# A cross attention's first steps in another order, and a bias row at full height

## The edit

The first two sequences get a norm of their own, in front of the weights' peaks; ScalarE norms sequence 0 there and TensorE turns its rows before it turns the peaks. The other six sequences are normed behind the rounding. The rounding of the value weight is signalled apart from that of the other two. One of the four pairs of value products stays before the scores of sequence 0, three come behind them. `bk_row` has 128 partitions instead of one: zeros, and the row in partition 0; the matmul that adds it reads a 128 x 128 tile of ones. The list of banks follows the new order.

```diff
@@ -1291,7 +1291,7 @@
         bq_col, bk_col = sb("bq_col", [P, DC]), sb("bk_col", [P, DC])
         bv_row = sb("bv_row", [P, D])
         kT, wk_all = sb("kT", [P, DC, KEYS]), sb("wk_all", [P, DC, KEYS])
-        bk_row = sb("bk_row", [1, KEYS])
+        bk_row = sb("bk_row", [P, KEYS])
         v = sb("v", [SK, B, D])
         top, sums, inv = sb("top", [P, TT]), sb("sums", [P, 2, TT]), sb("inv", [P, TT])
         probs = sb("probs", [P, TT, SK])
@@ -1339,7 +1339,8 @@
         w_loaded = [sem("w_loaded0"), sem("w_loaded1")]
         over = AcrossMax(core, ctx, "c_over", 3, 6, 7)
         av_added, back_added = sem("av_added"), sem("back_added")
-        w_round, v_made = sem("w_round"), sem("v_made")
+        w_round, v_made, blank = sem("w_round"), sem("v_made"), sem("blank")
+        v_round, all_normed = sem("v_round"), sem("all_normed")
         pre_full, pre_out, v_full, cols_full, cols_out = (
             sem(n) for n in ("pre_full", "pre_out", "v_full", "cols_full", "cols_out"))
         normed, rows_made, rows_turned, rows_out = (sem(n) for n in ("normed", "rows_made", "rows_turned", "rows_out"))
@@ -1351,8 +1352,8 @@
         outT_full, outT_out, back_full = sem("outT_full"), sem("outT_out"), sem("back_full")
 
 
-        early = ["c0", "c1", "cols", "gw", "wq", "k0", "k1"] + [f"v{i}" for i in range(B // 2)] + ["wk0", "wk1", "bk", "gwT"]
-        early += ["rows00", "rows01", "scores0", "rows10", "rows11"]
+        early = ["c0", "c1", "cols", "rows00", "rows01", "gw", "wq", "k0", "k1", "v0", "wk0", "wk1", "bk", "scores0"]
+        early += [f"v{i}" for i in range(1, B // 2)] + ["gwT", "rows10", "rows11"]
         early_bank = {job: n % EARLY for n, job in enumerate(early)}
         in_order = []
         for b in range(B + GATE_STEPS):
@@ -1481,7 +1482,7 @@
                         for c in range(DC):
                             nc.tensor.matmul(dst, xnT[:, c, t * P:(t + 1) * P], wk_all[:, c, b * SK:(b + 1) * SK],
                                              start=(c == 0), stop=False)
-                        last = nc.tensor.matmul(dst, core.ones_row[:], bk_row[0:1, b * SK:(b + 1) * SK], start=False, stop=True)
+                        last = nc.tensor.matmul(dst, ones[:], bk_row[:, b * SK:(b + 1) * SK], start=False, stop=True)
                     last.then_inc(sc_full, 1)
 
                 def turn_weights(b):
@@ -1582,6 +1583,17 @@
                                                     start=(c == 0), stop=(c == DC - 1))
                     last.then_inc(gates_full, 1)
 
+                def value_rows(i):
+
+                    bank = early_bank[f"v{i}"]
+                    take(f"v{i}")
+                    for j in range(2):
+                        b = 2 * i + j
+                        for c in range(DC):
+                            last = nc.tensor.matmul(ps[0:SK, bank, j * D:(j + 1) * D], cT[:, c, b * SK:(b + 1) * SK], w[:, 2, c, :],
+                                                    start=(c == 0), stop=(c == DC - 1))
+                    last.then_inc(v_full, 1)
+
                 pe.wait_ge(loaded, 16 * 9)
                 for c in range(DC):
                     take(f"c{c}")
@@ -1593,6 +1605,8 @@
                 nc.tensor.transpose(ps[:, early_bank["cols"], 0:B * FC], b1_rows[:], ident[0:B * FC, 0:B * FC])
                 nc.tensor.transpose(ps[:, early_bank["cols"], B * FC:B * (FC + DC)], b2_rows[:],
                                     ident[0:B * DC, 0:B * DC]).then_inc(cols_full, 1)
+                for c in range(DC):
+                    rows(0, c, f"rows0{c}")
                 pe.wait_ge(gw_part, 1)
                 pe.sem_inc(gw_part, -1)
                 take("gw")
@@ -1614,15 +1628,9 @@
                         last = nc.tensor.matmul(ps[:, early_bank[f"k{m}"], :], w[:, 1, c, m * P:(m + 1) * P], cT[:, c, :],
                                                 start=(c == 0), stop=(c == DC - 1))
                     last.then_inc(pre_full, 1)
-                for i in range(B // 2):
-                    bank = early_bank[f"v{i}"]
-                    take(f"v{i}")
-                    for j in range(2):
-                        b = 2 * i + j
-                        for c in range(DC):
-                            last = nc.tensor.matmul(ps[0:SK, bank, j * D:(j + 1) * D], cT[:, c, b * SK:(b + 1) * SK], w[:, 2, c, :],
-                                                    start=(c == 0), stop=(c == DC - 1))
-                    last.then_inc(v_full, 1)
+                pe.wait_ge(v_round, 1)
+                pe.sem_inc(v_round, -1)
+                value_rows(0)
                 pe.wait_ge(pre_out, DC + 1 + DC)
                 for m in range(DC):
                     take(f"wk{m}")
@@ -1635,16 +1643,16 @@
                     last = nc.tensor.matmul(ps[0:1, early_bank["bk"], :], bq_col[:, c:c + 1], kT[:, c, :],
                                             start=(c == 0), stop=(c == DC - 1))
                 last.then_inc(pre_full, 1)
+                pe.wait_ge(pre_out, total[pre_out])
+                scores(0, "scores0")
+                for i in range(1, B // 2):
+                    value_rows(i)
                 pe.wait_ge(gw_round, 1)
                 pe.sem_inc(gw_round, -1)
                 take("gwT")
                 for c in range(DC):
                     last = nc.tensor.transpose(ps[:, early_bank["gwT"], c * E:(c + 1) * E], gw[:, c * P:(c + 1) * P], ident[0:E, 0:E])
                 last.then_inc(gw_turned, 1)
-                for c in range(DC):
-                    rows(0, c, f"rows0{c}")
-                pe.wait_ge(pre_out, total[pre_out])
-                scores(0, "scores0")
                 for c in range(DC):
                     rows(1, c, f"rows1{c}")
                 pe.wait_ge(v_made, B // 2)
@@ -1804,6 +1812,8 @@
                     act.sem_inc(r_turned, -1)
                     nc.scalar.activation(g_rT[:].rearrange("p t c q -> p (t c q)"), ps16(bank), ACT.Copy).then_inc(r_out, 1)
 
+                act.wait_ge(blank, 1)
+                act.sem_inc(blank, -1)
                 act.wait_ge(loaded, 16 * 9)
                 for c in range(DC):
                     early_out(cT[:, c, :], ps[:, early_bank[f"c{c}"], :])
@@ -1812,21 +1822,23 @@
                 cols = early_bank["cols"]
                 nc.scalar.activation(b1_col[:], ps[:, cols, 0:B * FC], ACT.Copy)
                 nc.scalar.activation(b2_col[:], ps[:, cols, B * FC:B * (FC + DC)], ACT.Copy).then_inc(cols_out, 1)
+                act.wait_ge(normed, 1)
+                act.sem_inc(normed, -1)
+                normalise(0)
+                for c in range(DC):
+                    rows_turned_out(c, early_bank[f"rows0{c}"])
                 early_out(wqT[:].rearrange("p c n -> p (c n)"), ps[:, early_bank["wq"], :])
                 for m in range(DC):
                     early_out(kT[:, m, :], ps[:, early_bank[f"k{m}"], :], bk_col[:, m:m + 1])
                 for m in range(DC):
                     early_out(wk_all[:, m, :], ps[:, early_bank[f"wk{m}"], :])
-                early_out(bk_row[:], ps[0:1, early_bank["bk"], :])
-                act.wait_ge(normed, 1)
-                act.sem_inc(normed, -1)
-                normalise(0)
-                for c in range(DC):
-                    rows_turned_out(c, early_bank[f"rows0{c}"])
+                early_out(bk_row[0:1, :], ps[0:1, early_bank["bk"], :])
                 normalise(1)
                 powers(0)
                 for c in range(DC):
                     rows_turned_out(c, early_bank[f"rows1{c}"])
+                act.wait_ge(all_normed, 1)
+                act.sem_inc(all_normed, -1)
                 normalise(2)
                 for b in range(B + GATE_STEPS):
                     if b < B:
@@ -2015,12 +2027,26 @@
                     for t in range(TT):
                         row_statistics(core, b * TT + t)
 
+                nc.vector.memset(bk_row[:], 0.0).then_inc(blank, 1)
                 nc.vector.memset(ones[:], 1.0)
                 nc.vector.memset(gw_sum[:], 0.0)
                 nc.vector.memset(up[:], ROUND)
                 nc.vector.memset(minus_up[:], -ROUND)
+                def normed_rows(part, done):
+
+                    dve.drain()
+                    for n in range(part.start, part.stop):
+                        nc.vector.bn_aggr(ln.mean_var[:, n, :], ln.stats[:, n, :])
+                    dve.drain()
+                    nc.vector.tensor_scalar(ln.var[:, part], ln.mean_var[:, part, 1], ln.eps, None, ALU.add)
+                    dve.drain()
+                    rsqrt(nc, dve, ln.rstd[:, part], ln.var[:, part], ln.half[:, part], ln.tmp[:, part])
+                    nc.vector.scalar_tensor_tensor(out=shift[:, part], in0=ln.mean_var[:, part, 0], scalar=-1.0, in1=ln.rstd[:, part],
+                                                   op0=ALU.mult, op1=ALU.mult).then_inc(done, 1)
+
                 for b in range(2):
                     statistics(b)
+                normed_rows(slice(0, 2 * TT), normed)
```

(32 more changed lines are left out.)

## What the kernel has to compute

```python
def _L0_xattn_ref(q, k, v, Wq, bq, Wk, bk, Wv, bv):
    def _quantize_kernel(kern):
        ...
        s = 2.0 * jnp.maximum(jnp.abs(qmin), jnp.abs(qmax)) / MAX_BITS
        return jnp.round(kern / s) * s
    qp = jnp.einsum('bsi,id->bsd', q, _quantize_kernel(Wq)) + bq
    kp = jnp.einsum('bsi,id->bsd', k, _quantize_kernel(Wk)) + bk
    vp = jnp.einsum('bsi,id->bsd', v, _quantize_kernel(Wv)) + bv
    dk = jnp.float32(kp.shape[-1])
    logits = jnp.einsum('bqd,bkd->bqk', qp, kp) / jnp.sqrt(dk)
    attn = jax.nn.softmax(logits, axis=-1)
    return jnp.einsum('bqk,bkd->bqd', attn, vp)
...
x = x + _L0_attn_ref(_layernorm(x, axis=-1), ...)
x = x + _L0_xattn_ref(_layernorm(x, axis=-1), ctx_1024, ctx_1024, ...)
x = x + _L0_ffn_ref(_layernorm(x, axis=-1), ...)
x = x + _L1_attn_ref(x, ...)
```

## The kernel as it stood

| | |
|---|---|
| time, median of 3 runs | 2017.07 us (2006.48 to 2020.03) |
| the profiled execution: time, span | 2017.01 us, 2015.2 us |
| busy, TensorE / VectorE / ScalarE | 1628.0 / 1474.3 / 1240.3 us |
| 1025 to 1037 us: TensorE busy, granted clock | 8.66 us, 0.62 |
| 1037 to 1060 us: TensorE busy, granted clock | 21.80 us, 0.53 |
| 1060 to 1085 us | 24.05 us, 0.80 |
| 1085 to 1110 us | 24.03 us, 0.80 |
| 1110 to 1135 us | 24.03 us, 0.84 |
| 1135 to 1160 us | 23.34 us, 0.96 |
| 1160 to 1185 us | 23.34 us, 1.00 |

### One profiled run, no edit

One profiled execution on the slowest core, in us unless ns is written; L12 is line 12 of the kernel. 1 busy time (PEld: TensorE's weight loads), 2 busy tenths in 40 slices (PEclk: granted clock), 3 DMA queues, 4 the chain that ended last, 5 costly groups with the idle time before them and its releaser, 6 DMA issues. The chain is left out here.

```text
span 2015.2 us, 40570 instructions
## 1 busy us (share of the span) xinstructions
PE 1628.0 (81%) x13654; PEld 1057.4 (52%) x13654; DVE 1474.3 (73%) x3107; ACT 1240.3 (62%) x2331; POOL 896.5 (44%) x884
## 2 busy tenths in 40 slices
PE   3889999999999999998499997223564699896777
PEld 1456666666666656565367775122332466665433
DVE  6887878888787878787533677686782777876865
ACT  2677777777777777777134675544784444444745
POOL 0546677676767677676200000037443456552000
PEclk9999999999999999999768898655776799996799
DMA  7222323233232323232302230245013202221002
GB/s 211 56 57 59 74 57 75 61 71 71 60 72 59 74 58 75 56 75 54 105 15 84 84 111 16 96 154 188 11 42 87 89 27 39 35 28 22 1 13 72
DMA packets 171124, 135.69 MB, mean 67 GB/s; under 512 B 82259, under 2 KB 153782, under 8 KB 170678
## 3 DMA queue, kind: packets, MB, share of 16 engines
q1 hardware_dynamic: 165558, 118.59, 22.5%
q0 software_dynamic: 5376, 14.69, 3.7%
HBM read 61.92 MB, written 12.58 MB: 37 GB/s over the span
## 5 line engine op out<-in xcount | busy, mean ns | idle before, releaser
L983 POOL TENSOR_TENSOR a_ops<-a_ident_down,a_top 64x256 f16<-64x256 f32 x256 | 255.4, 998 | 309.1 <-DVE a_top L765 299.0
L765 DVE TENSOR_REDUCE a_top<-ps 128x2 f32<-128x1024 f32 x256 | 312.3, 1220 | 106.2 <-DVEq L764 106.0
L620 ACT ACTIVATE a_p_hi<-ps 128x512 f16<-128x512 f32 x512 | 314.6, 614 | 78.3 <-ACTq L618 78.2
L621 ACT ACTIVATE a_probs<-ps 128x512 f32<-128x512 f32 x512 | 320.2, 625 | 0.0
L994 POOL TENSOR_TENSOR a_p_lo<-a_probs,a_p_hi 128x1024 f16<-128x1024 f32 x128 | 272.3, 2127 | 22.4 <-issue 9.1
L494 PE MATMUL ps<-a_ops 128*128 128x512 f16 x512 | 195.1, 381 | 19.7 <-PEq L489 18.1
L514 PE MATMUL ps<-a_v_hi,a_p_hi 128*128 128x65 f16 x2048 | 203.0, 196 | 3.2 <-PEq L507 3.2
L517 PE MATMUL ps<-a_v_lo,a_p_hi 128*128 128x64 f16 x2048 | 203.0, 194 | 0.0
L518 PE MATMUL ps<-a_v_hi,a_p_lo 128*128 128x65 f16 x2048 | 202.9, 195 | 0.0
L514 PEld LDWEIGHTS ps<-a_v_hi,a_p_hi 128*128 128x128 f16 x2048 | 189.9, 99 | 18.5 <-issue 5.0
L517 PEld LDWEIGHTS ps<-a_v_lo,a_p_hi 128*128 128x128 f16 x2048 | 189.0, 99 | 14.4 <-issue 0.8
(11 more groups left out here) (533 smaller groups left out, 3738.7 us busy)
## 6 DMA issues: line engine op xcount, KB each, us to landing
a_ops<-a_qk SPq DMA_DIRECT2D x384, 128.0 KB, 2.4
f_w<-in_L_ffn_W_dram SPq DMA_DIRECT2D x16, 1024.0 KB, 7.9
a_qd<-a_qk SPq DMA_DIRECT2D x128, 64.0 KB, 2.3
g_stage<-in_L_attn_gp_w_dram SPq DMA_DIRECT2D x8, 1024.0 KB, 6.4
X<-in_x_dram SPq DMA_DIRECT2D x8, 512.0 KB, 10.0
expert_rows<-gate_u SPq DMA_DIRECT2D x8, 512.0 KB, 2.8
g_stage<-in_L_attn_dp_w_dram SPq DMA_DIRECT2D x8, 512.0 KB, 7.8
expert_out<-e_c_out SPq DMA_DIRECT2D x8, 512.0 KB, 2.9
```

The source lines that it names most:

```text
L620: nc.scalar.activation(p_hi[:, h % 2, k, :], scores, ACT.Exp, bias=PROBS_UP, scale=score_scale)
L621: nc.scalar.activation(probs[:, h % 2, k, :], scores, ACT.Exp, bias=PROBS_UP, scale=score_scale).then_inc(powers_made, 1)
L765: nc.vector.tensor_reduce(top[:, c % 2, 2 * pair:2 * pair + 2], ps[:, ROW:ROW + 2, :], AX.X, ALU.max).then_inc(row_taken, 1)
L983: made = nc.gpsimd.tensor_tensor(ops[other, c % 2, i, B_Q, part * HALF:(part + 1) * HALF].rearrange("p (j q) -> p j q", q=HD), ident_down[ ...
```

## Measured

The kernel now needs 1.6% less time.

The changed kernel took 1982.29 us (median of 4 runs, 1979.59 to 1985.36) beside 2012.55 us for the kernel before (4 runs, 2006.48 to 2020.03): a ratio of 0.984, 95% interval 0.9807 to 0.9872. The profiled execution has a span of 1980.3 us against 2015.2 us, 34.9 us less.

What follows compares the result with a forecast made beforehand. TensorE was taken to set the end, fed late at the block's start and then held at a lowered clock. Gains of 6 + 7 + 7 = 20 us led to a forecast of 1997 us, range 1983 to 2013.

Steps and rivals of the forecast that it cites:

- three gains of the forecast: Block's start 6 us, first sequence at full clock 7 us, half of the later clock falls 7 us; sum 20 us.
- First step: Start of the block: query weights 3.4 us later, first scores near 1024, loop near 1034.3 instead of 1040.1; gain 6 us.
- Second step: First sequence of the loop: without the wait for the first rows the clock stays high; 24.95 to about 17.5, 7 us.
- Third step: Later sequences, 27.7 us with a clock fall, 24.3 without: full-height bias row may stop four, 14 us; half counted, 7.
- Fourth step: In the scores: the bias row's own matmuls keep their 64 columns and cost nothing more.
- strongest way to the other side: Later peaks push weights back 4 us, clock falls again within scores, later falls land elsewhere; nothing left, near 2022 us.

## Review

### Why the prediction was wrong

The forecast was 1997 us, within 1983 to 2013; the kernel took 1982.29 us. The way was right, the size was a third too small: 20 us forecast, 30.3 us by the medians. The 20 us were taken off 2017 us, the median of three runs; with the fourth it is 2012.55. The two profiled executions differ by 34.9 us. In them the three gains of the forecast, 6 + 7 + 7 us, came to 6.7 + 9.7 + 24.1 us, counted from the block's first matmul, less 1.4 us by which the block began later and 4.1 us behind the start of the last loop step.

**The main cause.** The full height of the bias row holds TensorE at its higher clock. With the padding alone and the old order the kernel takes 0.9842 of the time before (0.9823 to 0.9861); with the new order alone 0.9925 (0.9909 to 0.9942). In the trace, loop steps 1 and 2, which fell to the lower clock, took 27.7 us and take 21.64 us; four such steps (1, 2, 3 and 6) give 24.1 us together. Some 5 us of each are the clock, 1.1 us the bias matmuls, which at full height no longer hold up their neighbours. That work with one row is what lets the clock fall was shown by two kernels in the new order: with one one-row matmul of 256 columns a sequence in place of the padded ones the clock held (steps of 21.57 us); with that matmul made four times in a row it did not: the steps took 27.8 us and the whole gain was gone (ratio 1.0016). Of the 6.3 us by which its steps were longer, 1.3 us were the added matmuls themselves and 5.0 us the clock. Whether the change of height from matmul to matmul adds to the falls stays open.

**First step, the block's start: right in size, but not by the order alone.** The prediction had the query weights 3.4 us later, the first scores near 1024 instead of 1030.3 and the loop near 1034.3 instead of 1040.1, 6 us. Measured: the weights' turn at 1010.70 instead of 1006.06, the first scores at 1024.98, the loop at 1034.87: 5.3 us, in a trace in which the block's first matmul, the context's turn, came 1.4 us later than before (998.27 against 996.83). Counted from that matmul the weights are 3.2 us later and the loop 6.7 us earlier. With the new order alone the loop is, in its one trace, only 3.8 us earlier: the clock falls behind the first scores, and the value products there take 7.08 us instead of 5.39.

**Second step, loop step 0 stays at full clock: right in outcome, but for another reason than was given.** It was to save 7 us, from 24.95 to about 17.5, because the gap ahead of the first rows was closed. It saved 9.7 us (15.28). That the wait ahead of the first rows lets the clock fall is borne out: with the padding alone the wait stays, and the clock is at 0.59 from 1037 to 1060. But with the order alone the gap is closed, and the clock falls inside that step all the same: it takes 21.30 us. Only 3.65 us come from the order; the other 6.0 us need the padded row with it. The padding alone, with the gap, gives 23.19. The 17.5 us were too long besides: with one-row tiles at full clock the step would take 16.4 us, an estimate from its 15.28 us and four times 0.28 us.

**Third step, the later falls: the step that failed.** The prediction said "four such falls cost 14 us together" and counted half, 7 us. All four went, and each was worth 6.0 us instead of 3.4, 24.1 us in sum. The halving was a doubt that the profile could not settle; the price was misread. It set steps of 27.7 us against later ones of 24.3 us as the same work with and without the fall. The later steps hold more: the gate's turns and matmuls, and waits for ScalarE. The early step without a fall takes 22.76 us, as the changed kernel with a bias of 64 rows instead of 128 shows (step 1, its clock at 1.00), so a fall costs 4.95 us. The profile before could have told as much. Timeline of TensorE in its steps 1 and 4, the work behind the scores:

```profile
1072.13 1.93 PE L1515 MATMUL ps<-ident,f_w 128*128 128x128 f32 x8
1073.99 3.78 PE L1502 MATMUL ps<-c_v,c_probsT 64*128 64x256 f32 x8
1077.69 6.05 PE L1549 MATMUL ps<-f_xnT,f_wT 128*128 128x512 f32 x8
...
1156.25 1.09 PE L1515 MATMUL ps<-ident,f_w 128*128 128x128 f32 x8
1157.52 1.96 PE L1502 MATMUL ps<-c_v,c_probsT 64*128 64x256 f32 x8 [0.17 <-ACT c_probsT L1745]
...
1159.63 3.68 PE L1549 MATMUL ps<-f_xnT,f_wT 128*128 128x512 f32 x8
```

The same three groups take 11.76 us in step 1, where the clock fell, and 6.73 us in step 4, where it held: 5.0 us, where the difference of the whole steps was 3.4.

**Fourth step, "The row's own matmuls keep their 64 columns and cost nothing more": missed.** They cost less. At full clock the tiles of the scores start 0.67 us apart with the row at full height, and 0.95 us apart with one row or with 64. That is 1.1 us a step, and with the 4.95 us it makes the 6.0 us. The Trainium skill, in "TensorEngine Tiling (Array Packing)", section Key Properties, says that "Changing tiling mode (not just tile) drains the TensorE"; the trace agrees in that a lower matmul between full ones costs 0.28 us more a tile, equally at 1 and at 64 rows. That the 0.28 us are such a drain is an inference; no run looks inside them. In steps 4 and 5, which took 24.3 us before and after, the shorter scores end in a longer wait for ScalarE (1.29 us ahead of the value products instead of 0.17) and bring nothing.

**The prediction's strongest way to the other side** was that the clock would fall again within the scores and nothing would be left, 2022 us. With the order alone it does fall, and still the kernel takes 0.9925 of the time.

**Behind the loop.** The last loop step starts 39.0 us earlier, the first store of the experts' outputs some 37 us, the span ends 34.9 us earlier. Some 4 us are given back in the two later stages. From the start of the last step to the end it was 788.0 us before and 792.1 in the changed kernel, 791.9 with the order alone, 788.6 with the padding alone, but 787.8 with the single one-row matmul in the new order. These are single executions, and the cause stays open.

### What to carry to other kernels

Where TensorE sets the end, read the granted clock beside its busy share, and look for low matmuls (few rows) in the stretch ahead of each fall, not only for waits. A bias added from one row by a matmul can be padded with zeros to full height for one memset, or added for several tiles by a single matmul: here the two left the same loop steps, 21.64 and 21.57 us. To price a fall of the clock, compare one stretch of work at both levels, instruction by instruction, not two loop steps that only look alike. When a change joins two measures, run each by itself: here the small edit to one operand brought more than the new order (31.1 and 15.5 us by the medians).

### What the runs showed of the hardware that was not expected

- The clock fell in the midst of unbroken work. In the kernel before, TensorE works without a gap from 1095.23 on, and the eight turns (transposes) of `f_w` at 1100.11 take 1.97 us instead of 1.04; the wait ahead of that stretch, 0.97 us, is as long in the changed kernel, where the clock holds. In the table "Why this matters for your kernels" of the Trainium skill's "TensorE: Matmul & The Clock Gate" the advice is to avoid idle gaps between bursts; here that is not enough: with the order alone TensorE was busy for 25.00 of the 25 us from 1060 to 1085 at a mean clock of 0.80.
- What the rows do counts. Back-to-back one-row matmuls of 256 columns, 1.9 us a sequence, let the clock fall; 0.63 us of them did not. At 64 rows, in the one execution that was profiled, the clock held in three of the steps in which it fell with one row (1, 2 and 6) and fell in two (0 and 3); by the medians that kernel was no faster than with one row in the same order (2002.16 and 2002.81 us). Why it held in steps 4 and 5 even with one row was not settled.
- A matmul lower than its neighbours delays both itself and them: 0.36 us instead of 0.22 for the row's matmul, and 0.59 instead of 0.45 for the four ahead of it.
